# Transposing by DMA in place of TensorE in a windowed attention and MLP layer

**Profiler page.** One profiled execution on the slowest core, in us unless ns is written; L12 is line 12 of the kernel. 1 busy time (PEld: TensorE's weight loads), 2 busy tenths in 40 slices (PEclk: granted clock), 3 DMA queues, 4 the chain that ended last, 5 costly groups with the idle time before them and its releaser, 6 DMA issues.

```text
span 733.2 us, 12074 instructions; the slowest of 8 cores (731.6 to 733.2 us)
## 1 busy us (share of the span) xinstructions
PE 709.6 (97%) x4094; PEld 338.9 (46%) x4094; DVE 398.4 (54%) x817; ACT 252.0 (34%) x735; POOL 101.8 (14%) x204
## 2 busy tenths in 40 slices
PE   6999989999999999999999999999999999999996
PEld 3444434444444444444444444444444444444442
DVE  0677754777775234777684325877672324434223
ACT  1455643454443122545451213454441212111012
POOL 6002001112011011112111101111110102111000
PEclk9999999999999999999999999999999999999999
DMA  8999903335355004547155015346243105444011
GB/s 119 168 188 290 315 30 144 125 129 159 105 145 145 29 30 144 173 143 174 59 144 144 30 57 194 132 128 180 89 139 90 59 29 201 144 146 141 1 58 57
DMA packets 23674, 91.21 MB, mean 124 GB/s; under 512 B 2624, under 2 KB 2624, under 8 KB 22592
## 3 DMA queue, kind: packets, MB, share of 16 engines
q0 software_dynamic: 18864, 73.67, 36.7%
q1 hardware_dynamic: 4608, 16.52, 6.3%
q10 hardware_dynamic: 144, 0.26, 0.1%
HBM read 62.39 MB, written 8.39 MB: 97 GB/s over the span
## 4 chain that ended last, share of the span: by engine, by line
PE 86%; DVE 5%; DMA 3%; issue 3%; ACT 1%; POOL 1%; DVEq 0%; ACTq 0%; POOLq 0%
PE ps L427 46%; PE ps L600 21%; PE ps L551 8%; PE ps L519 4%; DMA xb<-xfc 3%; PE ps L503 2%; PE ps L534 2%; DVE nm L666 2%; PE ps L611 1%; PE ps L564 1%; DVE rb L628 1%; DVE eb L678 1%; ACT eb L796 1%; POOL hbuf L858 1%; PE ps L461 0%
## 5 line engine op out<-in xcount | busy, mean ns | idle before, releaser
L427 PE MATMUL ps<-xb,wgu_sb 128*128 128x512 bf16 x1536 | 341.0, 379 | 0.1
L427 PEld LDWEIGHTS ps<-xb,wgu_sb 128*128 128x128 bf16 x1536 | 146.0, 98 | 180.1 <-issue 11.0
L796 ACT ACTIVATE eb<-ps,nm 128x256 bf16<-128x256 f32 x256 | 118.0, 473 | 138.6 <-DVE nm L666 138.6
L600 PE MATMUL ps<-wdres,hbuf 128*128 128x512 bf16 x720 | 159.0, 379 | 0.0
L709 DVE SCALAR_TENSOR_TENSOR tb<-tb,ps 128x512 f32<-128x512 f32 x96 | 65.8, 685 | 87.6 <-ACT tb L818 87.5
L600 PEld LDWEIGHTS ps<-wdres,hbuf 128*128 128x128 bf16 x720 | 69.7, 98 | 82.0 <-issue 0.6
L777 ACT ACTIVATE x2s<-rb,ln 128x1024 bf16<-128x1024 f32 x31 | 35.6, 1149 | 161.3 <-DVE ln L633 161.3
L818 ACT ACTIVATE tb<-ps 128x512 f32<-128x512 f32 x96 | 57.2, 600 | 98.3 <-PE ps L427 97.8
L885 POOL DMA_DIRECT2D wgu_sb<-wgu x96 | 53.2, 559 | 238.6 <-PE ps L427 234.9
L714 DVE SCALAR_TENSOR_TENSOR hbuf<-tb,ps 128x512 bf16<-128x512 f32 x96 | 66.0, 688 | 25.4 <-PE ps L427 20.1
L666 DVE TENSOR_REDUCE nm<-ps 128x4 f32<-128x1024 f32 x64 | 77.8, 1215 | 2.8 <-PE ps L503 2.7
(11 more groups left out here) (79 smaller groups left out, 359.6 us busy)
## 6 DMA issues: line engine op xcount, KB each, us to landing
wgu_sb<-wgu POOLq DMA_DIRECT2D x96, 512.0 KB, 3.5
rb<-xtm SPq DMA_DIRECT2D x16, 512.0 KB, 7.0
rb<-brep POOLq DMA_DIRECT2D x16, 512.0 KB, 6.6
y<-rb SPq DMA_DIRECT2D x15, 512.0 KB, 2.6
wdres<-wd POOLq DMA_DIRECT2D x3, 2048.0 KB, 16.6
hbuf<-wq POOLq DMA_DIRECT2D x8, 256.0 KB, 15.5
wpsb<-wp POOLq DMA_DIRECT2D x2, 1024.0 KB, 41.1
xb<-xfc POOLq DMA_DIRECT2D x2, 512.0 KB, 9.3
```

Source lines behind the costliest of these rows:

```text
L427: last = t.matmul(out, lhs, rhs, start=i == 0, stop=i == len(pieces) - 1, tile_position=tpos)
L600: mm = t.matmul(bank(b + n)[:, 0:512], H_v[:, k, ti * 128:(ti + 1) * 128], wd_sb[:, k, n * 512:(n + 1) * 512], start=k == 0, stop=k == HC - 1)
L796: ex = s.activation(e_sb[:, u % NE, x, :], bank(b + h)[:, wt * 256:(wt + 1) * 256], AF.Exp, bias=nm_sb[:, u % 4, x:x + 1], accum_out=sums_ ...
```

**Timings so far.**

| profiled execution, slowest core | |
|---|---|
| device time, span of that core | 734.82 us, 733.2 us |
| spans of the 8 cores | 731.6 to 733.2 us |
| granted TensorE clock | 0.997 to 0.999 of full |
| busy: TensorE, VectorE, ScalarE, GpSimd | 709.6, 398.4, 252.0, 101.8 us |
| DMA engines busy, 289 to 351 us (gate and up stage of chunk 1 with attention of chunk 2) | 58% |
| weight loads for gate and up | 96 of 512 KB, 3.5 us to landing |

**Task.**

```python
q = x @ q_w.T                       # 1024 -> 16 heads x 64
k, v = split(x @ kv_w.T)            # one head each
attn = softmax(q k^T * 64**-0.5)    # within each window of 256 tokens
x = layernorm(x + (attn v) @ proj_w.T + proj_b)
h = silu(x @ (w_gate/127).T) * (x @ (w_up/127).T)     # 1024 -> 3072
x = layernorm(x + h @ (w_down/127).T)
```

**Modification.** In chunks 2 to 4 the softmax weights of a unit are transposed by a DMA that SyncE issues as soon as they are scaled (`ATD`), SBUF to SBUF, in place of eight TensorE transposes and a VectorE copy; `AV` waits for the landing of its two units, and the exponential that writes a buffer of weights anew waits for the transpose that read it. The residual tiles of those chunks go the same way (`x2D`). The scaling (`norm`) follows the maximum of the next unit at once, where it stood a step later. The bias of those chunks is added to the residual by VectorE from a copy in SBUF; before, a second DMA accumulated it. The gate and up buffer `tb` has two slots in place of three, with a wait to guard it. Chunk 1 stays as it was, save that the layout of the transposed weights is another.

```diff
-NTB = 3
+NTB = 2
@@ class Attn, slot()
-            if 0 <= k - 2 < NU:
+            if self.c == 0 and 0 <= k - 2 < NU:
                 put("AT", u - 2)
@@
             if 0 <= k - 1 < NU:
-                self.due = u - 1
-        def settle(self):
-            if self.due is not None:
-                put("norm", self.due)
-                self.due = None
+                put("norm", u - 1)
+                if self.c > 0:
+                    put("ATD", u - 1)
@@ chunk
-            if m in (12, 14):
-                put("bias", c + 1, (m - 12) // 2)
+            if m in (14, 16):
+                put("bias", c + 1, (m - 14) // 2)
@@ project
-        later(TR, lambda: between.append(("x2T", c, t, next_bank() if c == 0 else 7)))
+        if c == 0:
+            later(TR, lambda: between.append(("x2T", c, t, next_bank())))
+        else:
+            later(TR, lambda: put("x2D", c, t))
         if c > 0 and t < 2:
-            later(2, lambda: put("x0", c, t + 2))
-            later(7, lambda: put("bias", c, t + 2))
+            later(5, lambda: put("x0", c, t + 2))
+            later(14, lambda: put("bias", c, t + 2))
@@ buffers
+        brep_sb = sb("brep_sb", [128, DM], F32)
-        at_sb = sb("at", [128, NAT, 4, WIN], BF16)
+        at_sb = sb("at", [128, NAT, 2, 2, 2, 128], BF16)
@@ tensor_program, AV
-                    t.wait_ge(free[7], got(("AT", u + 1), 7))
+                    if u < NU:
+                        t.wait_ge(free[7], got(("AT", u + 1), 7))
+                    else:
+                        for uu in (u, u + 1):
+                            t.wait_ge(d_at[uu % NAT], at_loads(uu))
@@ tensor_program, G
+                    elif m == 0 and a == 0:
+                        t.wait_ge(d_x2, 16 * c * NTC)
@@ vector_program
+                elif kind == "bias" and step[1] > 0:
...
+                    r = rb_sb[:, proj_rb(c, ti), :]
+                    v.wait_ge(d_x0[proj_rb(c, ti)], 16 * x0_n[c, ti])
+                    v.tensor_tensor(r, r, brep_sb[:, :], ALU.add).then_inc(s_bias, 1)
@@ scalar_program, softmax
+                    if u - NE >= NU:
+                        s.wait_ge(d_at[(u - NE) % NAT], at_loads(u - NE))
@@ scalar_program, G
+                    if gm >= NTB:
+                        old = ("GU", (gm - NTB) // HC, (gm - NTB) % HC)
+                        s.wait_ge(free[pair[old] + 1], got(old, pair[old] + 1))
@@ sync_program
+                elif kind == "ATD":
+                    u = step[1]
+                    y.wait_ge(s_norm, u + 1)
+                    old = (u - NAT) // 2 * 2
+                    y.wait_ge(full[4], got(("AV", old), 4))
+                    y.dma_start_transpose(
+                        at_sb[:, u % NAT, :, :, :, :].rearrange("p h a b w -> p (h a b) w"),
+                        e_sb[:, u % NE, :, :].rearrange("p x w -> p (x w)")
+                    ).then_inc(d_at[u % NAT], 16)
+                elif kind == "x2D":
+                    _, c, ti = step
+                    y.wait_ge(s_out, out_n["LN1", c, ti])
+                    if ti == 0 and c > 1:
+                        old = pair["GU", c - 2, HC - 1] + 1
+                        y.wait_ge(full[old], got(("GU", c - 2, HC - 1), old))
+                    y.dma_start_transpose(
+                        xbuf((c + 1) % 2)[:, :, ti * 128:(ti + 1) * 128],
+                        x2s_sb[:, x2_slot(c, ti), :]).then_inc(d_x2, 16)
```

More of the change, by code:

```diff
@@ L107, in __init__ @@
         def __init__(self, c):
-            self.u0, self.k, self.due = NU * c, 0, None
+            self.c, self.u0, self.k = c, NU * c, 0
         def done(self):
@@ L213, in make_order @@
             att.slot()
-            att.settle()
             due += 2 if att.k < NU else 1
@@ L231, in make_order @@
             tick()
-            if beat % 3 == 1:
-                att.settle()
         assert att.done()
@@ L369, in build_program @@
         s_khi = sem("khi")
+        s_bias = sem("bias")
         s_max, s_recip, s_norm = sem("rowmax"), sem("recip"), sem("norm")
@@ L375, in build_program @@
         d_x = [[sem("x0a"), sem("x0b")], [sem("x1")], [sem("x2")], [sem("x3")]]
-        d_wkv = sem("dwkv")
+        d_wkv, d_brep = sem("dwkv"), sem("dbrep")
         d_wq = [sem(f"dwq{j}") for j in range(NPAIR)]
@@ L383, in build_program @@
         d_st = [sem(f"dst{r}") for r in range(NRB)]
+        d_at = [sem(f"dat{r}") for r in range(NAT)]
+        d_x2 = sem("dx2")
         d_last = [sem(f"dlast{n}") for n in range(2)]
@@ L388, in got, with at_loads @@
             return turn[use, b] + 1
+        def at_loads(u):
+            return 16 * sum(1 for v in range(NU, u + 1) if v % NAT == u % NAT)
         def x0_loads(c, t):
@@ L517, in tensor_program @@
                             for wt in range(2):
-                                off = h * 512 + cc * 256 + wt * 128
+                                off = h * 512 + wt * 256 + cc * 128
                                 mm = t.transpose(
@@ L535, in tensor_program @@
                                     bank(4)[h * 64:(h + 1) * 64, half * 256:(half + 1) * 256],
-                                    vt_sb[:, 2 * w + cc, :], at_sb[:, uu % NAT, 2 * h + cc, :],
+                                    vt_sb[:, 2 * w + cc, :], at_sb[:, uu % NAT, h, :, cc, :],
                                     start=cc == 0, stop=cc == 1, tile_position=(0, h * 64))
@@ L573, in tensor_program @@
                     a = 0 if kind == "G" else 1
-                    if m == 0 and a == 0:
+                    if m == 0 and a == 0 and c == 0:
                         xb = qbank["x2T", c, NTC - 1]
                         t.wait_ge(free[xb], got(("x2T", c, NTC - 1), xb))
+                    elif m == 0 and a == 0:
+                        t.wait_ge(d_x2, 16 * c * NTC)
                     if a == 0:
@@ L685, in vector_program @@
                     v.tensor_copy(
-                        at_sb[:, u % NAT, :, :],
-                        bankB(7)[:, 0:1024].rearrange("p (x w) -> p x w", x=4)
+                        at_sb[:, u % NAT, :, :, :, :].rearrange("p h a b w -> p (h a b w)"),
+                        bankB(7)[:, 0:1024]
                     ).then_inc(free[7], 1)
@@ L690, in vector_program @@
                     _, c, ti, b = step
-                    v.wait_ge(d_bias[proj_rb(c, ti)], 16 * x0_n[c, ti])
+                    if c == 0:
+                        v.wait_ge(d_bias[proj_rb(c, ti)], 16)
+                    else:
+                        v.wait_ge(s_bias, NTC * (c - 1) + ti + 1)
                     ln_head("LN1", c, ti, b, ("proj", c, ti), proj_rb(c, ti),
                             rb_sb[:, proj_rb(c, ti), :], 1.0)
+                elif kind == "bias" and step[1] > 0:
+                    _, c, ti = step
+                    if (c, ti) == (1, 0):
+                        v.wait_ge(d_brep, 16)
+                    r = rb_sb[:, proj_rb(c, ti), :]
+                    v.wait_ge(d_x0[proj_rb(c, ti)], 16 * x0_n[c, ti])
+                    v.tensor_tensor(r, r, brep_sb[:, :], ALU.add).then_inc(s_bias, 1)
                 elif kind == "out1":
@@ L894, in gpsimd_program @@
                                 wd_d[:, 8 * h:8 * h + 8, :]).then_inc(d_wd[h], 16)
-                elif kind == "bias":
+                elif kind == "bias" and step[1] == 0:
                     _, c, ti = step
@@ L900, in gpsimd_program @@
                                 accum_op=ALU.add).then_inc(d_bias[rb], 16)
+                    if ti == NTC - 1:
+                        g.dma_start(brep_sb[:, :], brep_d[:, :]).then_inc(d_brep, 16)
                 elif kind == "ln1":
```

**Effect.** The edit saved 3.5% of the run time.

The changed kernel takes 709.75 us (708.76 to 709.97) against 735.01 us beside it: a ratio of 0.9648, interval 0.9629 to 0.9667. The forecast was 709 us, faster. In some runs of some kernels the granted clock of one or both dies fell to between 0.81 and 0.94 and the time rose (up to 871.82 us for the kernel before); all times and ratios here are those of the other runs.

The account below looks back on a forecast made before the run. TensorE's matmuls were taken as the limit: 735.2 us less 27.0 us of transposes (21.6 and 5.4) gives 708.2, plus about 1 us of stalls, so 709 us, range 704 to 768.

Parts of the forecast that it names:

- 48 sets of eight transposes for softmax weights: Score-step slots of chunks 2 to 4: each loses 0.45 us of transposes on TensorE, 48 times, 21.6 us in all.
- 12 for residual tiles: Residual tiles: eight transposes per tile cost 0.45 us in the chain; twelve such sets go, 5.4 us.
- The other parts: Bias transfers and up buffers: claimed not to be on the path, with no time counted for them.
- stalls at the start of chunks: Start of chunks: about 1 us added to the 708.2 us sum.
- VectorE is not on the path: VectorE loses copies out of PSUM and gains twelve bias adds; claimed off the path, so no time counted.
- The strongest case for a slower kernel: Transposes slow beside weight loads land after about 10.5 us; 24 value steps wait 2.7 us each: 773 us; slower 0.36.
- the 7.8 us that the order of work leaves: Attention slots: weights are read two slots later, so some 7.8 us remain after scaling for the transposing DMA to land.
- the estimate that the forecast quoted: Transposing DMA: the Trainium skill's 350 to 400 GB/s would make 0.75 us for 256 KB; no run yet showed it.

**Why the prediction was right.**

**The main cause: TensorE no longer transposes.** The forecast took the limit to be TensorE, counted 48 sets of eight transposes for softmax weights and 12 for residual tiles, at 0.45 us each in the chain of waits, and took 27.0 us off. With all transposes put back on TensorE, with their VectorE copies, and everything else of the change kept, the kernel took 737.3 us; with them moved to the DMA it takes 709.75. That is 27.5 us for moving the transposes. TensorE is busy for 25.7 us less and idle for as long as before. From one chunk to the next the same score step came 160.7 us later before and 152.1 after (128.28 to 289.00, and 128.17 to 280.25 us): 8.6 us per chunk, where 20 sets of 0.45 us make 9.0.

**The other parts gain nothing, as said, but they cost 2.0 us.** The forecast gave about 1 us to stalls at the start of chunks. With the transposes on TensorE the rest of the change cost 2.0 us (737.3 against 735.27), and at another place. The scaling of the weights, moved to stand right behind the next maximum, now runs ahead of the layer norm beside the second projection; that one holds the PSUM banks of the next gate step. With the scaling put back, that kernel took 735.6 and 735.7 us. The bias adds on VectorE, 14.6 us in twelve pieces, were not the cause. In the changed kernel itself the same spot costs 0.3 us per chunk (5.93 us in place of 5.61), 0.9 in all; what putting the scaling back would gain there was not measured. The sum came out as near as it did because both terms were a little small and they have opposite signs: 27.0 and 1 in the forecast, 27.5 and 2.0 in the runs.

**"VectorE is not on the path" was the weak step, without harm to the sum.** The forecast counted the copies out of PSUM that VectorE loses as worth nothing. That was read from the kernel before; with less work on TensorE it no longer holds. A copy of 0.68 us put back on VectorE in each of the 48 units (a unit is a pair of heads in one window) made the changed kernel 723.5 us, 13.7 more: over half of the gain lost. In the plain slots, those with no layer norm, bias add or start of a chunk near them, a round of VectorE and ScalarE (maximum, exponential, tanh, gate and up) took 5.88 us with the copy, and TensorE's slots from one score step to the next 5.89 us on the average, so there the copy just fits. TensorE waited 7.4 us more for exponentials, and 5.0 of them where VectorE has a layer norm or a bias add to do as well. Idle transposes put back on TensorE, without copies, made the changed kernel 725.8 us and not 731.4, since they ran partly in waits for exponentials, which fell from 5.1 to 0.3 us. Both together made it 730.65 us, so the two costs overlap. The gain of 25 us needed both: TensorE without the transposes, and VectorE without the copies that went with them. The forecast counted only the first. It came out right because the change did both at once, and in this step that was luck.

**The transposes landed in time.** The strongest case for a slower kernel was that they land after 10.5 us, beyond the 7.8 us that the order of work leaves; its 773 us lay outside the forecast's own range, which ended at 768. They landed in 3.7 us, beside weight loads that went from 3.5 to 4.0 us. That the deadline is there was shown by issuing each transpose one slot later: 20 value steps (the matmuls that read the transposed weights) then waited 22.3 us in all, and the kernel took 741.95 to 747.18 us, slower than before the change. So about 4 us of slack, at the median landing, stand between this gain and a loss.

**The transposing DMA ran slower than the estimate that the forecast quoted.** The queue that carries the transposes took 6.3% of 16 engines' 733.2 us before and 20.5% of 707.2 us after: 98.8 us more for 60 transposes, 1.65 us for 256 KB, or 159 GB/s, beside the weight loads. By the same measure its plain transfers ran at 358 GB/s before (16.52 MB in 46.2 us). The Trainium skill (Advanced Engine Details and Errata, X-Bar Transpose (TRN2)) expects 350 to 400 GB/s, from which the forecast had estimated 0.75 us; this trace shows less than half of that rate. The sum did not rest on it.

**What to carry to other kernels.**

Before taking work off the engine that sets the end, measure what the engines behind it need, in the plain slots and above all at the spots where they have more to do: here the round behind TensorE just fitted the plain slots even with the copies, most of the waits came beside a layer norm or a bias add, and the gain came whole only because the change also relieved VectorE. A transpose with two slots of slack was a good candidate for a DMA here; work out by when it must land, counting from the end of the instruction that makes its input, and check the landing against that. When instructions of one engine are moved in its order, look for what they now delay: with the transposes on TensorE, a layer norm that frees PSUM banks cost some 0.5 us in each chunk by standing behind a scaling that nobody needed so early.

**What the runs showed of the hardware.**

- A transposing DMA of 256 KB keeps SyncE's queue longer than a plain one of 512 KB: 1.23 and 1.36 us to issue, against 0.53 us. It moves its data in small packets: the queue carried 67,968 packets in place of 4,608, 1,056 more for each of the 60 transposes, some 250 bytes each.

The timeline of SyncE's queue after the change, 204 to 212 us:

```profile
205.06 1.36 SPq L963 DMA_TRANSPOSE xb<-x2s  x1
209.01 1.23 SPq L953 DMA_TRANSPOSE at<-eb  x1
210.34 0.53 SPq L946 DMA_DIRECT2D rb<-xtm  x1
```

- Short waits of TensorE can cost twice. With the transposes issued a slot late, TensorE waited 0.86 us and then 2.75 us, and the eight projections behind took 3.60 us where they took 1.90 in the timeline of the changed kernel: the lower of the two clock levels, 1.2 in place of 2.4 GHz. The granted clock of that stretch was 0.67, and 1.00 over the 90 us ahead of it, with four waits of up to 1.5 us. A wait alone does not decide it: with the copies put back on VectorE, the wait of 1.91 us behind the first projection was followed by eight projections in 3.57 us on the slowest core and in 1.90 us on the core with the shortest span. The windows of the run with the late transposes:

```profile
120.00:210.00 90.00, 86.25 (x460) 37.38 (x458) 58.51 (x124) 41.00 (x136) 11.99 (x23) 1.00 0.63 174
210.00:220.00 10.00, 6.39 (x26) 2.48 (x25) 5.45 (x11) 4.37 (x16) 0.00 (x0) 0.67 0.74 174
```
